# Products of zeros on TensorE in the waits of a sparse self-attention and of the norm ahead of the first experts

**Trace summary.** The page is one execution under the profiler, slowest core; times in us unless marked ns, Lnnn a source line. Parts: engine busy times, 40 slices in busy tenths (PEclk is TensorE's granted clock), DMA queues, the critical chain, the costliest instruction groups (busy, mean ns, idle before and its releaser), DMA issues.

```text
span 400.8 us, 5130 instructions; the slowest of 8 cores (393.1 to 400.8 us)
## 1 busy us (share of the span) xinstructions
PE 337.2 (84%) x1915; PEld 240.5 (60%) x1915; DVE 154.7 (39%) x339; ACT 137.1 (34%) x368; POOL 42.0 (10%) x49
## 2 busy tenths in 40 slices
PE   2978499989899979779999988888999999967532
PEld 2556268689677634544565756755777877845311
DVE  3720932236444255413142112237851104424345
ACT  1106544411465254312442323333223436510211
POOL 2049950000000110000000000110000000010010
PEclk9978658869999959967999999999999979995955
DMA  6972348947000289403877895304899200000000
GB/s 162 162 217 69 93 124 238 287 121 187 0 2 0 74 263 290 163 1 104 226 249 262 259 276 171 141 2 128 220 286 283 64 0 2 0 0 2 0 0 13
DMA packets 27039, 51.50 MB, mean 128 GB/s; under 512 B 4454, under 2 KB 16456, under 8 KB 26504
## 3 DMA queue, kind: packets, MB, share of 16 engines
q1 hardware_dynamic: 27016, 51.19, 44.5%
HBM read 51.04 MB, written 0.13 MB: 128 GB/s over the span
## 4 chain that ended last, share of the span: by engine, by line
PE 68%; DVE 11%; ACT 7%; DMA 6%; SPq 4%; issue 3%; POOL 1%; POOLq 0%; DVEq 0%; ACTq 0%
PE PS L395 30%; PE PS L1205 5%; DMA f0row<-in_f0row 4%; PE PS L834 3%; SPq L77 3%; PE PS L730 3%; PE PS L727 3%; PE PS L809 2%; DMA ring_wide<-in_x3wide 2%; PE PS L737 2%; PE PS L869 2%; PE PS L903 2%; PE PS L544 2%; PE PS L1078 1%; ACT x_D L750 1%
## 5 line engine op out<-in xcount | busy, mean ns | idle before, releaser
L395 PE MATMUL PS<-ring_stream,xnT 128*128 128x352 f32 (+1 forms) x136 | 54.3, 543 | 0.0
L395 PEld LDWEIGHTS PS<-ring_stream,xnT 128*128 128x128 f32 x136 | 26.3, 197 | 19.6 <-issue 13.3
L123 POOL TENSOR_TENSOR ln_rstd<-ln_var_eps,consts 128x1 f32<-128x1 f32 x13 | 7.2, 550 | 294.6 <-DVE ln_var_eps L113 294.6
L750 ACT ACTIVATE x_D<-PS 64x128 f32<-64x128 f32 x64 | 17.4, 271 | 40.0 <-PE PS L737 23.1
L1205 PE MATMUL PS<-ring_stream,at_PT 128*128 128x256 f32 (+1 forms) x118 | 28.0, 379 | 0.0
L1322 DVE SCALAR_TENSOR_TENSOR f_h<-PS,f_p,f_sg 128x176 f32<-128x176 f32 (+1 forms) x24 | 11.7, 515 | 33.3 <-PE PS L395 33.1
L1001 DVE TENSOR_REDUCE la_nmx<-PS 128x2 f32<-128x514 f32 x16 | 10.9, 682 | 31.9 <-PE PS L834 31.9
L1205 PEld LDWEIGHTS PS<-ring_stream,at_PT 128*128 128x128 f32 (+1 forms) x118 | 21.3, 190 | 2.3
L1241 ACT ACTIVATE f_sg<-PS 128x352 f32<-128x352 f32 (+1 forms) x17 | 9.0, 527 | 32.4 <-PE PS L395 28.6
L730 PE MATMUL PS<-ring_fold 64*96 64x64 f32 x128 | 20.0, 283 | 0.0
L951 ACT ACTIVATE la_P<-PS,la_nmx 128x257 f32<-128x257 f32 x32 | 14.9, 471 | 12.7 <-DVE la_nmx L1001 12.7
(11 more groups left out here) (308 smaller groups left out, 610.1 us busy)
## 6 DMA issues: line engine op xcount, KB each, us to landing
ring_stream<-in_f1stream SPq DMA_DIRECT2D x24, 512.0 KB, 5.6
ring_stream<-in_f2stream SPq DMA_DIRECT2D x18, 352.0 KB, 5.7
ring_stream<-in_x1wide SPq DMA_DIRECT2D x8, 448.0 KB, 8.7
ring_stream<-in_f2stream SPq DMA_DIRECT2D x9, 384.0 KB, 6.1
ring_fold<-in_x1down SPq DMA_DIRECT2D x16, 160.0 KB, 3.3
ring_fold<-in_x3down SPq DMA_DIRECT2D x16, 160.0 KB, 5.5
ring_stream<-in_f0stream SPq DMA_DIRECT2D x4, 512.0 KB, 7.5
ring_wide<-in_x3wide SPq DMA_DIRECT2D x16, 128.0 KB, 4.1
```

Source lines behind the costliest of these rows:

```text
L395: mm = pe.matmul(out, lhsT, rhs, start=(n == 0), stop=(n == len(pairs) - 1))
L750: a.activation(self.Dm[at:at + DC, new // 2, h * P:(h + 1) * P], ps[h * DC:(h + 1) * DC, self.AT_D:self.AT_D + P], ACT.Copy)
```

**Starting point.**

| | before |
|---|---|
| time, median of 3 runs | 402.29 us (399.15 to 403.59) |
| profiled execution, its own time | 402.99 us |
| its span on the slowest core (core 3) | 400.8 us |
| spans of the eight cores | 393.1 to 400.8 us |
| mean granted TensorE clock of the cores | 0.859 to 0.891 |
| PE busy | 337.2 us (84%) |
| DVE, ACT, POOL busy | 154.7, 137.1, 42.0 us |
| PE's share of the chain that ended last | 68% |
| HBM read | 51.04 MB |

**Reference program.**

```python
def _L1_attn_ref(x, ...):                      # 32 heads of 2, S = 32
    xn = layernorm(x) * gamma + beta           # xn, sim and the top 3 of sim per row give the mask
    ...
    q, k, v = heads(split(xn @ Wqkv.T + bqkv))
    scores = einsum('bhid,bhjd->bhij', q, k) / sqrt(2) + mask
    ao = einsum('bhij,bhjd->bhid', softmax(scores), v)
    return x + ao @ Wout.T + bout

def _L1_ffn_ref(x, router_w, gate_w, up_w, down_w):      # 8 experts of width 512
    w = _top_p_weights(softmax(x @ router_w.T), 0.9)
    return sum((silu(x @ gate_w[e].T) * (x @ up_w[e].T)) @ down_w[e].T * w[:, e:e+1] for e in range(8))

x = x + _L1_attn_ref(_layernorm(x), ...)
x = x + _L1_ffn_ref(_layernorm(x), ...)
x = x + _L2_xattn_ref(_layernorm(x), ...)      # third layer; its attention runs with r = 2
```

**Modification.**

`Attention` takes three counts of zero products in place of one number that was divided by 1, 4 and 2; the counts of r = 2 stay 4, 1 and 2, and those of r = 1, which were 0, are 3, 1 and 3: ahead of the wait for the exponential, ahead of the wait for the copied transpose, and ahead of the wait for the divided output. The norm of the first experts gets the counts of the second experts' norm, 3, 2, 2 and 1.

```diff
@@ Attention.__init__
-        self.idle = 4 if r == 2 else 0
+        self.idle = {1: (3, 1, 3), 2: (4, 1, 2)}.get(r, (0, 0, 0))
@@ Attention.tensor
-        g.warm(pe, self.idle, 0)
+        g.warm(pe, self.idle[0], 0)
         pe.wait_ge(s["exped"], r + 1)
         for c in range(self.TC):
             mm = pe.transpose(self.psT[:, c * P:(c + 1) * P], self.sc[:, c * P:(c + 1) * P], g.ident)
         mm.then_inc(s["turned"], 1)
         g.carry(pe, self.total, self.kept, self.resid)
-        g.warm(pe, self.idle // 4, 0)
+        g.warm(pe, self.idle[1], 0)
         pe.wait_ge(s["p_kept"], r + 1)
...
         mm.then_inc(s["weighed"], 1)
-        g.warm(pe, self.idle // 2, 0)
+        g.warm(pe, self.idle[2], 0)
         pe.wait_ge(s["normed"], r + 1)
@@ Experts.__init__
-        self.s, self.ln = g.ex, LayerNorm(g, counts=(3, 2, 2, 1) if r else None)
+        self.s, self.ln = g.ex, LayerNorm(g, counts=(3, 2, 2, 1))
```

**Forecast.** The prediction took TensorE and short chains through VectorE and ScalarE to bound the profiled core. Gains of 5.0 us less 0.7 for zeros gave 4.3 us; it forecast 398.2 us, range 394.8 to 401.8.

**Effect.** The kernel now needs 0.77% less time.

| | before | after |
|---|---|---|
| time, median of 20 runs | 402.58 us | 400.44 us |
| ratio, 95% interval | | 0.9923 (0.9894 to 0.9952) |
| profiled execution, its own time | 402.99 us | 400.99 us |
| its span on the slowest core | 400.8 us (core 3) | 398.9 us (core 6) |
| spans of the eight cores | 393.1 to 400.8 us | 387.3 to 398.9 us |

The ratio is about 3.1 us in 402.6, with an interval of 1.9 to 4.3 us. It is more than the 2.1 us between the medians because it leaves out executions in which the cores of one die ran at a lower clock for most of the program; on the chips of the experiments these were frequent, so that several kernels there have few or no times to compare and are judged by stretches of the trace, on the cores that were not touched.

What follows compares the result with a forecast made beforehand.

Steps and rivals of the forecast that it cites:

- The experts' share: First eight gate and up products after the norm: at full clock they give back 2.5 us (6.07 less 3.60).
- the norm's transposes, 0.3: Transposes of the norm before the experts: 0.69 us at half clock, giving back 0.3 us if the clock holds.
- The score transposes, the carry, the weighted sum, the projection and the router's product: Attention to router, all partly at half clock: about 2.2 us back, by an estimate taking a third off such work.
- The zeros fit their waits: At full clock, about 0.26 us each: eight fit the norm's 2.14 us wait, three the exponential's 2.24 us one.
- The price of the others: Three zeros before the output's transpose cost about 0.4 us, the one after the carry at most 0.3; 0.7 taken off.
- The likeliest case: Attention to first experts: the clock holds, saving 5.0 less 0.7, 4.3 us; the likeliest was put near this.
- both cases: Clock holds: 4.3 us saved; or it falls in the exponential's wait, returns within the attention, and about 2.5 us remain.
- The fall that the prediction read: After the 2.24 us wait for the exponential, TensorE's granted clock falls: 0.61, then 0.50 in 175 to 185 us.
- The case for slower: 1.5 us idle drops the clock, half up to the experts; zeros overrun norm's wait by over 1 us, attention's by 1.5: 405 us.

**Why the prediction was right, and where it was off.**

**The main cause.** The forecast was 398.2 us, 4.1 us under the 402.3 us of the kernel before in its first three runs, and the kernel took 400.44; by the ratio, 0.9923, the change saved about 3.1 us. It saved them because the clock of TensorE is full and not half where the first experts begin. From the norm's transposes to the first expert's transposed rows all cores took 11.6 to 11.8 us before and 8.76 or 8.77 after; the first eight gate and up instructions went from 6.07 to 3.68 us. To have that on all cores took both parts of the change. With the attention's zeros alone the stretch was 10.9 to 11.8 us and the kernel took 401.72 us, ratio 0.9962 with an interval that holds 1; with the norm's alone it was 10.8 to 11.2 us on six of eight cores, and the attention ahead of it, to the norm's transposes, took 11.2 to 14.2 us in place of 10.6 or 13.0. That the zeros act by keeping TensorE busy in the waits is argued from these runs; why the chip lowers the clock when it does is not shown.

**The experts' share, 2.5 us, and the norm's transposes, 0.3.** Right: 2.39 (6.07 less 3.68) and 0.25 us (0.69 less 0.44).

**The score transposes, the carry, the weighted sum, the projection and the router's product, 2.2 us by an estimate.** Right on four of eight cores, where it came to about 2.2: the attention's stretch fell from 10.57 to 8.97 us although its zeros cost 0.17, and the router's product from 1.02 to 0.61. On the four others that stretch stayed at 10.51 us, and of the term little more than the router's 0.41 us is seen.

**The zeros fit their waits.** Right: in the norm eight took 2.02 us and left 0.19 us of the 2.14 idle, and the three ahead of the exponential's wait left 1.50 of the 2.24. The Trainium skill, "TensorE: Matmul & The Clock Gate", section "Back-to-back issue gap", gives N / 2.4 + 2.5 ns from one isolated product to the next at the full clock, about 216 ns at 512 columns. The trace agrees: three zeros took 0.81 us where one takes 0.38, so 0.215 us for each further one.

**The price of the others, 0.7 us.** Too high, and the wrong way to look at them. With the one zero behind the carry and the three ahead of the output's transpose taken out, the attention was only 0.17 us shorter on cores that kept the clock (8.80 against 8.97 us), and on six of eight cores the clock fell before or within the norm's wait, so that its eight zeros took up to 3.6 us. With them in, it did so on one of 32. They had been counted as pure cost; they are part of what brings the clock to the norm.

**The likeliest case: the clock holds throughout, 4.3 us.** This is the step that failed. On four of eight cores, both of the slowest among them, the clock still fell after the exponential's wait, in which 1.50 us stayed idle: the score transposes took 1.68 us and not 1.09, and each part of the carry 1.06 and not 0.60. The attention to the norm's transposes took 10.51 us there, no better than the 10.6 of before, and 8.97 on the others. From the score transposes to the first expert's transposed rows six cores had taken 22.4 us before (and two 24.6 or 24.7); now the cores that fell took 19.27, 3.1 less, and those that held 17.74, 4.6 less. The prediction had both cases, at 2.5 and 4.3 us, and took the better one as the likelier. With eight zeros in that wait, and 0.42 us or less left idle, all eight cores took 8.92 to 8.98 us in each of two traces, but a second trace with three zeros also had no core at 10.51. The Trainium skill, "TensorE: Matmul & The Clock Gate", section "What's actually happening", says that the number of products that run slow varies between runs of one kernel. The trace agrees: four cores of eight had slow score transposes in the first trace of the kernel after, and none in the second.

How much of the missing time is due to this is not shown. The forecast gain of 4.1 us lies inside the measured interval of 1.9 to 4.3. The slowest core had a mean span of 400.3 us over five executions before and 396.9 over twelve after, 3.4 us less, where the mean over all cores went from 396.5 to 392.5, 4.0 less. The kernel with eight zeros ahead of the exponential's wait has no time to compare, and the mean span of its cores (392.4 and 392.7 us in two runs, against 392.8 and 391.7 with three) shows no gain.

**The fall that the prediction read.** It joined the 2.24 us wait for the exponential and the granted clock of 0.61 and 0.50 in 175 to 185 us. On that core, core 3 before, there were two falls. The clock was at half from 170 to 172 us, back at 1.00 from 173 to 176 us in the weighted sum and the first output products, and fell again in the output projection, 1.5 us after a wait of only 0.39 us. It is this second fall that the experts began with.

**The case for slower, 405 us.** It asked for a clock that falls in the exponential's wait and stays at half up to the experts. The first half came true on four cores, the second on none of the first trace: on the slowest core the clock was 0.59 from 170 to 171 us and 1.00 from 171 us on, in the weighted sum, and the zeros ahead of the output's transpose and in the norm ran at the full clock.

**Given back later?** The first trace after had a fall of the clock behind the second experts, worth 4 us, on five cores against two before. In a second trace of the same kernel it was one full fall among six cores, so it is not the change's doing as far as the runs show. In the first trace it has a large part in which core is slowest: core 6 began its score transposes at 167.06 us, core 3 at 167.45, and core 6 ended 5.3 us later, 3.0 of them in this stretch (53.73 against 50.73 us) and 1.5 in the attention.

**What to carry to other kernels.**

Price a filler product by the clock of what comes behind the wait, not only by the wait it fills: here four that looked like cost kept the clock up to the norm, and a filled norm with a clock already at half saved nothing on six of eight cores. Fill a chain of waits as a whole and look at every core, as the slowest one sets the time and may be in the state that the profiled core is not in. A wait filled to a third is a half measure: with 1.50 us idle the transposes behind it ran slow on 11 of 32 cores, with 0.42 us or none on none of 16. No count makes it certain: one core fell further on with every zero in place.

**What the runs showed of the hardware.**

- The clock fell with no idle time on TensorE. In the first trace of the kernel after, behind the second experts it dropped to 0.50 (310 to 320 us of the slowest core) while PE was busy for all of 5.00 us in each window, with products of 64 to 128 columns; it costs 4.0 us (53.7 against 49.7 us) and comes on some cores only. In its second trace, one core fell from 1.00 to 0.50 between 164 and 166 us, after TensorE had been busy for 4.97 us of the 5.00 before. So idle time is not the only thing that lowers it.
- How often the clock was down behind a wait went with the idle time left in it: the score transposes were slow on 16 of 16 cores behind 2.24 us, on 11 of 32 behind 1.50 us (0, 3, 4 and 4 of 8 in the four traces), and on none of 16 behind 0.42 us or less.
- A fall can come well after the wait that precedes it: on core 3 before, the waits for the exponential and for the divided output were 2.24 and 0.39 us, and the output projection, after 1.5 us of dense work behind the second wait, still ran its two instructions in 1.22 us, against 0.70 at the full clock. The two windows (us, busy time of PE, PEld, DVE, ACT, POOL, then the granted clock) show it:

```profile
175.00:176.00 1.00, 1.00 (x4) 0.41 (x4) 0.00 (x0) 0.20 (x1) 0.00 (x0) 1.00 0.02 8
176.00:177.00 1.00, 1.00 (x3) 0.50 (x2) 0.00 (x0) 0.00 (x0) 0.00 (x0) 0.53 0.00 0
```

- The stretch from the score transposes to the norm's has few values, not a spread: 8.97 or 10.51 us over eight cores in the first trace of the kernel after, and 10.6 or 13.0 before.
